# First block joined to the loop's block, group 0's q and k as plain fp32, two queues for its moves, listed orders for fill and drain

**Trace summary.** One profiled execution on the slowest core, in us unless ns is written; L12 is line 12 of the kernel. 1 busy time (PEld: TensorE's weight loads), 2 busy tenths in 40 slices (PEclk: granted clock), 3 DMA queues, 4 the chain that ended last, 5 costly groups with the idle time before them and its releaser, 6 DMA issues. The chain is left out here.

```text
span 393.6 us, 10441 instructions; the slowest of 8 cores (386.7 to 393.6 us)
## 1 busy us (share of the span) xinstructions
PE 366.8 (93%) x3370; PEld 312.2 (79%) x3370; DVE 268.5 (68%) x1343; ACT 316.9 (80%) x790; POOL 230.3 (59%) x350
## 2 busy tenths in 40 slices
PE   8699995999999999999999999989868997999993
PEld 3367795999999999999999999978743445868992
DVE  4547663687887887787787978965464445547755
ACT  2468883899999999999999999984658963478772
POOL 4636884798988989889889888679410003000002
PEclk9999996999999999999999999999999999999999
DMA  2695744445536446355365355100005000000001
GB/s 76 151 219 115 174 100 98 103 109 142 126 97 155 105 114 162 81 137 122 89 159 118 92 128 118 46 2 2 2 2 213 0 1 2 0 2 0 2 0 54
DMA packets 38280, 33.60 MB, mean 85 GB/s; under 512 B 4177, under 2 KB 29650, under 8 KB 38098
## 3 DMA queue, kind: packets, MB, share of 16 engines
q1 hardware_dynamic: 38226, 32.94, 33.8%
HBM read 11.43 MB, written 0.52 MB: 30 GB/s over the span
## 5 line engine op out<-in xcount | busy, mean ns | idle before, releaser
L729 ACT ACTIVATE work_a<-work_a 128x128 f32<-128x128 f32 x256 | 88.3, 503 | 3.6 <-DVE work_a L919 3.6
L919 DVE CUSTOM_DVE_ANT_0 work_a<-bank,mask 128x128 f32<-128x128 f32 x256 | 58.8, 285 | 36.7 <-PE bank L512 19.4
L503 PE MATMUL bank<-w_l,work_a 128*128 128x128 f32 x384 | 55.4, 282 | 0.9 <-ACT work_a L690 0.9
L503 PEld LDWEIGHTS bank<-w_l,work_a 128*128 128x128 f32 x384 | 49.8, 193 | 3.4 <-ACT work_a L690 2.1
L684 ACT ACTIVATE probs_hi<-bank 128x512 f16<-128x512 f32 x64 | 44.6, 697 | 8.3 <-PE bank L512 8.3
L571 PE MATMUL bank<-k_head,q_pairs 128*128 128x256 f32 x256 | 44.9, 298 | 6.4 <-issue 4.6
L855 DVE SCALAR_TENSOR_TENSOR probs_lo<-bank,probs_hi 128x512 f16<-128x512 f32 x64 | 43.2, 675 | 7.1 <-ACT probs_hi L684 7.1
L571 PEld LDWEIGHTS bank<-k_head,q_pairs 128*128 128x128 f32 x256 | 37.4, 193 | 10.2 <-issue 7.7
L690 ACT COPY work_a<-bank 128x384 f32<-128x384 f32 x64 | 37.1, 582 | 9.5 <-PE bank L476 9.4
L524 PEld LDWEIGHTS bank<-v_parts,probs_hi 128*128 128x128 f16 x768 | 38.3, 96 | 2.5 <-DVE probs_lo L855 1.3
L512 PE MATMUL bank<-ident,work_a 128*128 128x128 f32 x256 | 39.1, 276 | 1.1 <-DVE probs_lo L855 0.6
(11 more groups left out here) (180 smaller groups left out, 1000.2 us busy)
## 6 DMA issues: line engine op xcount, KB each, us to landing
q_pairs<-q_parts SPq DMA_DIRECT2D x64, 128.0 KB, 2.3
k_head<-k_parts SPq DMA_DIRECT2D x64, 128.0 KB, 2.6
work_a<-in_xt SPq DMA_DIRECT2D x16, 256.0 KB, 3.1
k_head<-k_parts SPq DMA_DIRECT2D x64, 64.0 KB, 2.1
work_a<-in_x SPq DMA_DIRECT2D x16, 256.0 KB, 3.0
lstm_w<-in_lstm_w SPq DMA_DIRECT2D x1, 2048.0 KB, 7.6
out<-fin SPq DMA_DIRECT2D x2, 256.0 KB, 2.0
wqkv<-in_wqkv SPq DMA_DIRECT2D x1, 192.0 KB, 3.5
```

The source lines that it names most:

```text
L503: mm = pe.matmul(z_bank(y)[:, b * D:(b + 1) * D], agg3[:, b % 2, k * N:(k + 1) * N], w_l1[:, k, :], start=(k == 0), stop=(k == 2))
L729: e = act.activation(scores[:, b % 2, cols], scores[:, b % 2, cols], ACT.Exp, bias=neg_max[:, b % 2, h:h + 1], scale=-1.0)
L919: op = dve.tensor_tensor_reduce(scores[:, b % 2, cols], (S0, S1)[b % 2][:, cols], mask[:], -1.0, 3.0e38, ALU.add, ALU.min, neg_max[:, b % ...
```

**Timings so far.**

| what | us |
|---|---|
| median of three runs | 392.12 |
| lowest and highest | 391.61, 392.68 |
| the profiled execution's own time | 395.35 |
| span of its slowest core (core 5) | 393.6 |
| spans of the other cores | 386.7 to 390.0 |
| TensorE busy on core 5 | 366.8 (93%) |
| ScalarE busy on core 5 | 316.9 (80%) |
| VectorE busy on core 5 | 268.5 (68%) |
| GpSimd busy on core 5 | 230.3 (59%) |

**Task.**

```python
x = ln(x + attention(x, W, adj))          # qkv = x @ W, 4 heads of 32, masked softmax, @ v
x = ln(x + sum_k adj_k @ (x @ W_k) + b)   # diagonal, upper and lower part of adj
x = ln(x + mlp(A_hat @ x))                # linear, batchnorm over all batches, relu, linear, batchnorm
x = ln(x + recurrent(x))                  # two graph layers, then windowed LSTM passes
```

**Modification.** The first block's streams become the heads of the loop block's streams, so no barrier stands between them. Group 0's q and k are one plain fp32 matmul each from the loaded tokens and weights; ScalarE makes the high part of the weights for the later groups, and VectorE takes group 0's low parts of q and k from the banks. wqkv is loaded on ScalarE's queue, and of group 0's twelve moves six are issued on ScalarE's queue and six on sync's. The clearing of the second key buffer has a semaphore of its own. The first five turns and the last two are replaced by lists per engine, and the loop's turn (TURN_*) stays for the nine between; the idle matmuls stand at other places. Some waits on q_out and k_out become waits on q_hi_done and k_hi_done.

```diff
@@ the first block: its streams become functions, called at the head of the loop's block
-        with nc.Block() as block:
...
-                sp.dma_start(xt_in[:, 0, :], io["xt"][:, 0:T]).then_inc(xt_ld[0], 16)
-                sp.dma_start(wqkv[:], io["wqkv"]).then_inc(wqkv_loaded, 16)
...
-                dve.wait_ge(xt_hi_done, 1)
-                dve.tensor_tensor(xt_lo[:], xt_in[:, 0, :], xt_hi[:].bitcast(F32), ALU.subtract) \
...
-                act.wait_ge(xt_ld[0], 16)
-                act.copy(xt_hi[:], xt_in[:, 0, :]).then_inc(xt_hi_done, 1)
+        def set_up_sync(sp):
+            sp.dma_start(xt_in[:, 0, :], io["xt"][:, 0:T]).then_inc(xt_ld[0], 16)
...
+        def set_up_scalar(act):
+            act.dma_start(wqkv[:], io["wqkv"]).then_inc(wqkv_loaded, 16)
...
-        CLOCK_FIRST, CLOCK_FILL = 5, {0: 4}
-
-        CLOCK_GAPS = {(-1, "values", 0): (YB, 4), (0, "scores", 0): (S1, 6), (0, "transpose", 1): (YB, 8),
-                      (1, "transpose", 5): (YB, 6), (1, "transpose", 6): (YB, 6), (2, "scores", 8): (YB, 8)}
-        CLOCK_SUMS = 10
+        CLOCK_GAPS = {("values", 0): (YB, 14), ("queries", 1): (YB, 4), ("transpose", 3): (YB, 5),
+                      ("transpose", 5): (YB, 5), ("aggregate", 62): (S1, 5)}
+        FILLED, DRAINED = 5, G - 2
+        FILL_PE = (
+            ("queries", 0), ("keys", 0), ("values", 0), ("keys", 1), ("queries", 1), ("scores", 0), ("scores", 1),
+            ("scores", 2), ("transpose", 0), ("values", 1), ("scores", 3), ("attend", 0), ("transpose", 1),
+            ("keys", 2), ("anorm_t", 0), ("row_bias", 0), ("queries", 2), ("transpose", 2), ("attend", 1),
...
+        FILL_ACT = (
+            ("weights_high", 0), ("q_high", 0), ("k_high", 0), ("xt_high", 1), ("lay_keys", 0), ("lay_queries", 0),
+            ("v_first", 0), ("k_high", 1), ("v_second", 0), ("k_full", 1), ("q_high", 1), ("q_full", 1),
+            ("exp", 0), ("xt_high", 2), ("probs_high", 0), ("exp", 1), ("v_first", 1), ("probs_high", 1),
...
+        FILL_DVE = (
+            ("clear_keys", 0), ("weights_low", 0), ("k_low", 0), ("mask", 0), ("q_low", 0), ("degrees", 0),
+            ("v_left", 0), ("max", 0), ("max", 1), ("scale_adjacency", 0), ("probs_low", 0), ("max", 2),
+            ("attention_scale", 0), ("v_left", 1), ("max", 3), ("probs_low", 1), ("attention_out", 0),
...
+        DRAIN_PE = (
+            ("queries", 15), ("aggregate", 47), ("scores", 56), ("transpose", 55), ("attend", 54), ("scores", 57),
+            ("mix", 47), ("keys", 15), ("transpose", 56), ("scores", 58), ("attend", 55), ("scores", 59),
...
+            ("aggregate", 56), ("aggregate", 57), ("aggregate", 58), ("mix", 56), ("attend", 63), ("mix", 57),
+            ("aggregate", 59), ("hidden", 12), ("mix", 58), ("mix", 59), ("aggregate", 60), ("aggregate", 61),
+            ("mix", 60), ("neighbours", 13), ("mix", 61), ("aggregate", 62), ("aggregate", 63), ("neighbours", 14),
+            ("mix", 62), ("mix", 63), ("hidden", 13), ("neighbours", 15), ("hidden", 14), ("hidden", 15),
+            ("neighbours", 16), ("hidden", 16))
...
+        def in_loop(order, stage_of):
+
+            for c in range(FILLED, DRAINED):
+                for stage, ahead in order:
+                    at = (c * GB if stage in BATCH_STAGES else c) + ahead
+                    if at >= 0:
+                        stage_of(stage, at)
...
+        def move(eng, done, to, src):
+            eng.dma_start(to.bitcast(F32), src.bitcast(F32)).then_inc(done, 16)
+
+        def lay_keys(eng, par, both):
+
+            for h in range(HEADS):
+                src = slice(HD * h, HD * (h + 1))
+                if both:
+                    move(eng, k_laid, k_head[src, par, :, :, h, :].rearrange("p a b n -> p (a b) n"),
+                         k_parts[src].rearrange("p a (b n) -> p (a b) n", n=N))
+                else:
+                    to = (HD * h + HALF) % D
+                    move(eng, k_laid, k_head[to:to + HD, par, 0, :, h, :],
+                         k_parts[src, 0].rearrange("p (b n) -> p b n", n=N))
+
+        def lay_queries(eng, par, part):
+
+            for pair in range(HEADS // 2):
+                src = slice(HALF * pair, HALF * (pair + 1))
+                to = (HALF * (pair + part)) % D
+                move(eng, q_laid, q_pairs[to:to + HALF, par, pair, :], q_parts[src, part])
...
+                            sp.wait_ge(next_bufs_set, 1)
 
                         need(sp, score_mm, (group - 1) * GB)
                         need(sp, q_hi_done, group + 1)
-                        lay_queries(par, 0)
-                        need(sp, k_hi_done, group + 1)
-                        lay_keys(par, both=False)
-                        need(sp, q_lo_done, group + 1)
-                        lay_queries(par, 1)
+                        lay_queries(sp, par, 0)
+                        if group:
+                            need(sp, k_hi_done, group + 1)
+                            lay_keys(sp, par, both=False)
+                            need(sp, q_lo_done, group + 1)
+                            lay_queries(sp, par, 1)
                         need(sp, k_lo_done, group + 1)
-                        lay_keys(par, both=True)
+                        lay_keys(sp, par, both=True)
                         if group + 2 < G:
...
                 def queries(group):
 
-                    need(pe, xt_lo_done, group + 1)
-
+                    if group == 0:
+                        pe.matmul(R0[:], wqkv[:, 0:D], xt_in[:, 0, :], start=True, stop=True).then_inc(q_mm, 1)
+                        return
+                    pe.wait_ge(qk_split, 2)
+                    need(pe, xt_lo_done, group)
+
+                    need(pe, q_hi_done, group)
                     need(pe, v_left, group)
                     split_product(R0[:], (wqk_hi[:, 0:D], wqk_lo[:, 0:D]), (xt_hi[:], xt_lo[:])).then_inc(q_mm, 1)
 
                 def keys(group):
 
-                    need(pe, xt_lo_done, group + 1)
-
-                    need(pe, k_out, group)
+                    if group == 0:
+                        pe.matmul(R1[:], wqkv[:, D:2 * D], xt_in[:, 0, :], start=True, stop=True).then_inc(k_mm, 1)
+                        return
+                    pe.wait_ge(qk_split, 2)
+                    need(pe, xt_lo_done, group)
+
+                    need(pe, k_hi_done, group)
+                    need(pe, k_out, group - 1)
+                    need(pe, k_lo_done, 1)
                     need(pe, g_lo, group - 4)
                     split_product(R1[:], (wqk_hi[:, D:2 * D], wqk_lo[:, D:2 * D]),
                                   (xt_hi[:], xt_lo[:])).then_inc(k_mm, 1)
 
                 def values(group):
 
-                    need(pe, q_out, group + 1)
+                    need(pe, q_hi_done, group + 1)
...
+                    elif stage == "lay_keys":
+                        act.wait_ge(bufs_set, BUFS_SET)
+                        need(act, k_hi_done, 1)
+                        lay_keys(act, 0, both=False)
+                    elif stage == "lay_queries":
+                        need(act, q_lo_done, 1)
+                        lay_queries(act, 0, 1)
...
+                    elif stage == "clear_keys":
+                        dve.memset(k_head[:, 1].rearrange("p a b h n -> p (a b h n)").bitcast(F32), 0.0) \
+                           .then_inc(next_bufs_set, 1)
+                    elif stage == "weights_low":
+                        dve.wait_ge(qk_split, 1)
+                        dve.tensor_tensor(wqk_lo[:], wqkv[:, 0:2 * D], wqk_hi[:].bitcast(F32), ALU.subtract) \
+                           .then_inc(qk_split, 1)
+                    elif stage == "q_low":
+                        need(dve, q_hi_done, 1)
+                        dve.scalar_tensor_tensor(q_parts[:, 1, :], R0[:], HD ** -0.5, q_parts[:, 0, :].bitcast(F32),
+                                                 ALU.mult, ALU.subtract).then_inc(q_lo_done, 1)
+                    elif stage == "k_low":
+                        need(dve, k_hi_done, 1)
+                        dve.tensor_tensor(k_parts[:, 1, :], R1[:], k_parts[:, 0, :].bitcast(F32), ALU.subtract) \
+                           .then_inc(k_lo_done, 1)
...
+                for stage, at in ordered(FILL_PE):
+                    stage_of(stage, at)
+                in_loop(TURN_PE, stage_of)
+                for stage, at in ordered(DRAIN_PE):
+                    stage_of(stage, at)
...
```

More of the change, by code:

```diff
@@ new lines, in set_up_sync, with set_up_gpsimd @@
+        def set_up_sync(sp):
+            sp.dma_start(xt_in[:, 0, :], io["xt"][:, 0:T]).then_inc(xt_ld[0], 16)
+            sp.dma_start(adjt[:], io["adjt"]).then_inc(adj_loaded, 16)
+            sp.dma_start(adj[:], io["adj"]).then_inc(adj_loaded, 16)
+            sp.dma_start(rows[:], io["rows"]).then_inc(rows_loaded, 16)
+        def set_up_gpsimd(pool):
+            pool.memset(idle_operand[:], 0.0).then_inc(idle_set, 1)
```

(176 more changed lines are left out.)

495 lines of the change are left out of this document (169 added, 326 removed), and 20 rows, old and new, of tables (DRAIN_DVE, DRAIN_POOL, FILL_POOL).

**Predicted.** The prediction took TensorE and ScalarE as filled between the block's two ends, so only start, fill and drain would gain: 392.1 - 6 - 2 - 2 = 382 us, range 376.5 to 387.5.

**After the run.** Run time went down by 2.4%.

The changed kernel took 382.47 us (median of four; 381.99 to 383.40) against 391.87 us for the kernel before on the same chip. The ratio is 0.9761, with a 95% interval of 0.9736 to 0.9786: faster by 9.4 us.

A forecast was written before the change was run, and what follows sets the result against it.

The forecast's parts named there:

- The start: Head of the block: without the split and with two queues, first scores at about 13.7 us, 6 us earlier, all on the path.
- way to slower: First groups: key moves and loads still bind, ScalarE issues moves, a new order waits wrongly; about 395 us, slower 0.08.
- The fill: First groups, around 60 us: issuing q and k of the next groups earlier returns part of 3.5 us lost, say 2 us.
- The drain: End of the block: ScalarE waits 6.6 us for aggregation, a chain of small steps; reordering may shorten it by 2 us.

**Why the total was right and its terms were not.**

The forecast was 382 us and the kernel took 382.5, but the sum was made of 6 us from an earlier start, 2 from the fill and 2 from the drain, and the time came from elsewhere. The main cause of the measured gain is the new order of the stages in the fill, with its idle matmuls thinned to fit, and the new order of the drain. With the old drain put back alone the end of the block (from batch 48 to the statistics of the hidden layer) took 86.9 us in place of 80.55 and the ratio to the kernel before was 0.993 in place of 0.976. With the old fill put back alone the probabilities of batch 20, which mark the end of the fill, came at 97.75 us in place of 91.5, and the ratio was 0.993 too.

**The start: 6 us forecast, 0.45 measured, and worth about 1.4.** The step said that the first scores would run at 13.7 us in place of 19.8, and that all of it lay on the path. Both halves failed. On core 5 they ran at 19.48, 5.8 us later than forecast: 3.0 us of that is lost before q and k are out, 2.7 us in the landing of the last moves.

- TensorE was said to be free when tokens and weights land. It was not: sixteen idle matmuls stood in its queue until 7.84 us, so q and k were out at 9.56 us, not 6.6. That was to be seen in the trace before, where the same row runs to 7.86. The weights were missing from the step too: they were there at about 5.1 us, the tokens alone at 4.2.
- The moves were said to land 2.1 us after their issue. The last ones, on the second queue, took 4.8 us. Two queues brought their issue forward by 3.1 us, to the time when the DMA engines were full: the DMA share from 10 to 20 us rose from 0.69 to 0.88 on core 5. With the loads that follow them held back until the moves had landed, the last moves landed in 2.3 us and the first scores came at 17.15 us. The Trainium skill, "DMA: Bandwidth & Descriptors", section "Issuing engines are not separate DMA queues", says that DMAs started by different engines run on the same 16 DMA engines and interleave; the trace agrees: the last moves, issued by ScalarE, landed in 4.8 us beside the loads that the sync engine issued, and in 2.3 without them.
- Even earlier scores do not count. With eight idle matmuls fewer the first scores came 1.45 us earlier and the statistics of the hidden layer 1.2 us later; with the loads held back, 2 us earlier and the statistics 0.4 us earlier. With the old start put back, all new orders kept, the statistics came 1.4 us later. In these kernels (loads held back, eight idle matmuls fewer, changed, old start) first scores at 17.15, 17.65, 19.1 and 19.55 us gave batch 20 at 91.05, 92.2, 91.5 and 92.8 us. What sets the end of the fill, then, is not when the first group begins. The forecast had named this giving back of the early start, to moves and loads, as its way to slower; it took the start's share, and the time fell by other shares.

**The fill: 2 us forecast, 3.9 measured** from the first scores to batch 20. The forecast took it from one stall, 3.5 us of TensorE around 60 us on the slowest core. That stall was mostly that core's own: from 60 to 70 us ScalarE was busy 3.5 us on core 5, 7.1 on core 4 and 9.35 on core 0. What all cores gained was ScalarE work: from 19 to 90 us ScalarE was busy 55.8 to 62.4 us before and 63.9 to 66.5 after. The forecast did not count the idle matmuls, 44 of them in that window before and 10 after, 11.7 and 2.05 us of core 2's TensorE. They are not the cause by themselves: the old order with only ten of them brought batch 20 at 97.55 us, and the new order with 44 at 96.95, both as late as before (96.1). Only both together gave 91.5. Among cores with the same granted clock, 0.95 from 19 to 90 us, and few idle matmuls, the order was worth about 3 us (92.1 to 92.9 against 95.3 to 95.7); the other five cores of the old order had 0.91 to 0.94 and came at 97.3 to 100.1.

**The drain: 2 us forecast, 5.3 measured.** The mechanism was right, a chain of small steps that another order shortens, and the size was off. ScalarE's 6.6 us of waiting for the aggregation fell to 0.5, and came back as 6.6 with the old drain. The forecast counted a third of that wait.

The two errors cancel: 5.5 us too many at one end, 5 too few in the rest. That the time came out near the forecast is luck, and no sign that the path was understood.

What stays open: what in detail bounds the fill, once order and idle matmuls fit each other. ScalarE is busy up to 66.5 of 71 us there, which leaves little, but no run took work from ScalarE alone, and none held the clock still. In the drain the order and five idle matmuls (about 1 us of TensorE) changed together.

**What to carry to other kernels.**

An earlier first step of a pipeline need not come through its fill: here leads of 1.45 and 2 us were none and 0.4 us at the statistics. So read off when a late batch passes, not when the first one starts. Idle matmuls that keep the clock belong to one order of the work: when the order changes, count them again. Left in the new order, 34 of them cost 5.5 us at batch 20; taken out of the old order, they won nothing and the clock fell. A second issuing queue brings issue forward, but look at the landing too: here the issue came 3.1 us earlier and the landing took 2.7 us longer, with the DMA share from 10 to 20 us at 0.88.

**What the runs showed of the hardware.**

Early in the kernel a product took twice its time. With eight idle matmuls in place of sixteen, two plain products of equal size followed each other on core 5, the first from 5.13 us in 2.06 us and the second from 6.99 in 1.05; behind sixteen, from 7.68, both took 1.02. TensorE had stood still for only 0.16 us in front of the slow one. The idle matmuls show the same two speeds: sixteen ahead of the products took 6.47 us, and fourteen of the same size behind them 3.19. So the product that began 2.55 us earlier brought k out only 1.5 us earlier (8.04 against 9.56).

The clock also fell again. After a wait of 2.4 us for the moves, and the first scores, the granted clock of the changed kernel's core 5 was 0.50, the 1.2 GHz level, from 21 to 27 us (mean 0.66 from 20 to 30):

```profile
20.00:30.00 10.00, 9.21 (x59) 7.60 (x58) 6.29 (x42) 6.45 (x18) 6.39 (x8) 0.66 0.83 199
```

A small step of VectorE grew in its new neighbourhood. The mask (128x128) took 0.23 us before, with GpSimd idle; in the changed kernel it took 1.31, from 10.83 to 12.14 us on core 5, while GpSimd ran its subtraction from 10.79 to 12.06:

```profile
10.79 1.27 POOL L1197 TENSOR_TENSOR xt_lo<-work_a,xt_hi 128x512 fp32r<-128x512 f32 x1 [2.35 <-ACT xt_hi L893]
10.83 1.31 DVE L1024 TENSOR_SCALAR mask<-adj 128x128 f32<-128x128 f32 x1
```

It stands ahead of q's low part, which was done at 12.74 us all the same, before ScalarE's queue was free for its moves at 12.96. The Trainium skill, "SBUF — State Buffer", section "Who interferes with whom", says that a tensor_scalar in a two-port mode and a GpSimd instruction exclude each other for the whole instruction; this pair agrees, with 1.31 against 0.23 us.
